# A cross-attention rebuilt on stacked operands, its score matmuls issued for two heads at a time

**Trace summary.** How to read it: one execution, slowest core, us unless ns; L and a number is a source line. 1 busy time by engine, 2 the same in 40 slices (tenths; PEclk the granted TensorE clock), 3 DMA queues, 4 the chain that set the end, 5 groups by cost and what they waited for, 6 DMA issues and landing times.

```text
span 373.4 us, 6332 instructions
## 1 busy us (share of the span) xinstructions
PE 335.7 (90%) x2260; PEld 205.6 (55%) x2260; DVE 260.2 (70%) x487; ACT 176.3 (47%) x365; POOL 134.8 (36%) x149
## 2 busy tenths in 40 slices
PE   4996999999768999999999999999977999999990
PEld 1471343335535455555555555554445788888880
DVE  1529899987365487889898989989665436444656
ACT  1121443333223376667676777786628334334320
POOL 2869999992221020212213122201163022222203
PEclk9998999999855699999999999999999999999996
DMA  8910000000110011222222222210000052111003
GB/s 265 370 58 2 0 2 1 2 1 2 28 28 20 11 29 32 73 72 73 54 60 63 74 72 69 68 38 4 1 2 1 4 193 90 58 56 58 1 0 112
DMA packets 14462, 20.00 MB, mean 54 GB/s; under 512 B 2008, under 2 KB 10968, under 8 KB 14304
## 3 DMA queue, kind: packets, MB, share of 16 engines
q1 hardware_dynamic: 14432, 19.61, 17.5%
HBM read 14.20 MB, written 1.08 MB: 41 GB/s over the span
## 4 chain that ended last, share of the span: by engine, by line
PE 64%; DVE 15%; POOL 12%; issue 4%; ACT 2%; DMA 1%; POOLq 0%; DVEq 0%; SPq 0%; ACTq 0%
PE bank L1080 13%; PE bank L987 9%; PE bank L956 8%; POOL a_masked L434 6%; PE bank L1110 6%; PE bank L1040 5%; DVE b_nmax L724 5%; PE bank L871 4%; POOL a_masked L448 4%; PE bank L1000 3%; PE bank L969 3%; DVE b_rope L748 2%; PE bank L1011 2%; PE bank L875 2%; PE bank L926 2%
## 5 line engine op out<-in xcount | busy, mean ns | idle before, releaser
L724 DVE TENSOR_REDUCE b_nmax<-bank 128x2 f32<-128x512 f32 x128 | 85.9, 682 | 27.7 <-PE bank L987 27.6
L553 ACT ACTIVATE x_px<-bank 128x512 f32<-128x512 f32 x128 | 76.0, 596 | 45.3 <-PE bank L1000 43.9
L987 PE MATMUL bank<-b_kmx,b_qx 64*128 64x512 f32 x128 | 65.2, 527 | 5.9 <-DVE b_nmax L724 5.7
L1000 PE MATMUL bank<-b_qx,b_kmx 64*128 64x256 f32 x256 | 64.9, 336 | 0.0
L1080 PE MATMUL bank<-b_hT,b_kmx 128*128 128x512 f32 x216 | 53.2, 396 | 0.0
L987 PEld LDWEIGHTS bank<-b_kmx,b_qx 64*128 64x128 f32 x128 | 24.1, 194 | 45.9 <-issue 32.6
L1080 PEld LDWEIGHTS bank<-b_hT,b_kmx 128*128 128x128 f32 x216 | 39.5, 188 | 8.4 <-DVE b_hT L771 0.4
L956 PE MATMUL bank<-x_px,b_vst 128*32 128x256 f32 x512 | 41.1, 394 | 1.1 <-ACT x_px L553 0.7
L1000 PEld LDWEIGHTS bank<-b_qx,b_kmx 64*128 64x128 f32 x256 | 38.7, 190 | 3.1 <-issue 2.0
L434 POOL TENSOR_TENSOR a_masked<-a_QT,b_con 128x1024 f32<-128x1024 f32 x16 | 37.5, 2365 | 0.4 <-PE bank L926 0.4
L1110 PE MATMUL bank<-b_kmx 128*128 128x256 f32 x216 | 28.7, 283 | 0.6 <-DVE b_kmx L810 0.6
(11 more groups left out here) (123 smaller groups left out, 540.6 us busy)
## 6 DMA issues: line engine op xcount, KB each, us to landing
b_kmx<-b_kstage SPq DMA_DIRECT2D x64, 64.0 KB, 2.0
f_wb<-wrows SPq DMA_DIRECT2D x8, 512.0 KB, 3.7
b_wgu<-in_wgu SPq DMA_DIRECT2D x9, 256.0 KB, 2.7
b_wdn<-in_wdn SPq DMA_DIRECT2D x9, 128.0 KB, 2.7
p_xT<-in_xT SPq DMA_DIRECT2D x2, 512.0 KB, 5.1
p_sel<-in_sel SPq DMA_DIRECT2D x1, 1024.0 KB, 9.4
b_x<-in_x SPq DMA_DIRECT2D x1, 1024.0 KB, 11.7
b_cx<-in_ctx SPq DMA_DIRECT2D x1, 1024.0 KB, 13.9
```

The lines of the kernel that those rows point to most:

```text
L553: a.activation(px[:, tb // 4, S2_HEAD[tb % 4]].rearrange("p c q -> p (c q)"), bank[:, 5 + t % 2, :], ACT.Exp, scale=float(XD) ** -0.5).the ...
L724: v.tensor_reduce(nmax[:, (k + 1) % 2, t // 4, (t // 2) % 2, 2 * (t % 2):2 * (t % 2) + 2], bank[:, 3 + t % 2, :].rearrange("p (h k) -> p h ...
L987: mm(bank[:, 3 + t % 2, :], qx[r, s, gr, P * c:P * c + P], kmx[r, s, 4 * gr + 2 * hp:4 * gr + 2 * hp + 2, :].rearrange("p h k -> p (h k)") ...
L1000: last = mm(bank[:, 5 + t % 2, D * c:D * c + D], kmx[r, s, 4 * gr + j, P * c:P * c + P], qx[r, s, gr, :], start=True, stop=True, skip_grou ...
```

**Starting point.**

- median of 3 runs: 372.98 us (370.75 to 373.19)
- the profiled execution: 375.23 us, span 373.4 us
- busy: PE, DVE, ACT, POOL: 335.7, 260.2, 176.3, 134.8 us
- mean granted TensorE clock: 0.951 of full speed

**Task.**

```python
q = split_heads(_proj(x, Wq, bq))          # x, c: (16, 64, 256)
k = split_heads(_proj(c, Wk, bk))
v = split_heads(_proj(c, Wv, bv))
q = _apply_rotary(q_emb, q)
k = _apply_rotary(k_emb, k)
scores = jnp.einsum('bhtc,bhsc->bhts', q, k) / math.sqrt(K_CH)   # (16, 8, 256, 256)
p_attn = jax.nn.softmax(scores, axis=-1)
out = jnp.einsum('bhts,bhsc->bhtc', p_attn, v)
...
x = _layernorm(x + _proj(out, Wo, bo), axis=-1)
```

**Change tried.** The selector matmuls, the staging copies and the DMA into `kmx` are gone. The rotated high and low parts of a pair are written to DRAM (`scr`), and three strided DMAs per sequence read them into `qk`, in which every head owns 32 rows. A first score tile is then one head's 256 queries by 256 keys over 31 rows, and a second score tile of the same position uses the same 32 rows. On TensorE the scores of two positions are issued one after the other, and the other work of both comes behind them. The division of the weighted values goes through TensorE transposes (`pvs`, `on_x`, `ont`) in place of VectorE's, the output projection is one matmul per pair, the bias of the values is folded into that of the output, and the factors of the norm and of the RMS norm are made on GpSimd and applied on ScalarE. The pipeline has one `x_step` fewer at its end.

```diff
-MAXROW = 24
-CREDIT = 32
+MAXROW = 31
...
+    scr = nc.dram_tensor("xscr", (2, P, 6, D), F32, kind="Internal").ap()
...
-        kmx = sb("kmx", [P, 4, XH, D], F32R)
-        qx = sb("qx", [P, 4, 2, D], F32R)
-        kstage = sb("kstage", [P, 2, 2, D], F32R)
...
+        qk = sb("qk", [P, 4, 2, 2, D], F32R)
...
-            x_step(B + 3, B + 3)
...
+                if k % 2 and valid(k, m, 3):
+                    n = pair_of(m, k, 3)
+                    sp.wait_ge(x_lo, done(2 * n + 1))
+                    sp.dma_start(scr[n % 2, :, 0:4], hilo[:, n % 2].bitcast(F32)).then_inc(x_scr, 16)
+                    sp.dma_start(scr[n % 2, :, 4:6], hilo[:, n % 2, 0:4:3].bitcast(F32)).then_inc(x_scr, 16)
...
+                    rows = scr[(b // 2) % 2, 64 * (b % 2):64 * (b % 2) + 64].rearrange("(g r) f q -> r g (f q)", g=2)
+                    for c, f in enumerate((4, 0, 2)):
+                        sp.dma_start(qk[c::4, s].rearrange("p g w q -> p g (w q)").bitcast(F32),
+                                     rows[:, :, D * f:D * f + 2 * D]).then_inc(x_qk[s], 16)
...
+                        wait_free(sc, x_y, n, 1)
+                        a.copy(ont[:], bank[:, 1, 0:D]).then_inc(x_onte, 1)
...
+                    if t == 4 and valid(k, m, -1):
+                        sc.wait_ge(x_pv, done(2 * (m - 1) + 1))
+                        wait_free(sc, x_tn, m - 1, 1)
+                        a.copy(pvs[:].rearrange("p g q -> p (g q)"), bank[:, 7, :]).then_inc(x_pvs, 1)
...
-                        v.transpose(tn[:, s].rearrange("p a b -> p (a b)"), bank[:, 7, :]).then_inc(x_n1, 1)
...
-                        v.transpose(onx[:, (k - 1) % 4].rearrange("p g q -> p (g q)"),
-                                    tn[:, s].rearrange("p a b -> p (a b)")).then_inc(x_norm, 1)
...
+                def scores(t):
                     if valid(k, m, 1):
-
-                        m1, s = m + 1, (k + 1) % 4
-                        gr, c, hp = t // 4, (t // 2) % 2, t % 2
+                        s, gr, j = (m + 1) % 4, t // 4, t % 4
+                        r = slice(XROW * j, XROW * j + MAXROW)
                         if t == 0:
-                            pe.wait_ge(x_stack[0], done(m1))
-                        if t < 2:
-                            wait_km(pe, m1, k + 1, t)
-                        pe.wait_ge(x_max, free(8 * m1 + t, 2))
-                        r = slice(64 * hp, 64 * hp + 64)
-                        mm(bank[:, 3 + t % 2, :], qx[r, s, gr, P * c:P * c + P],
-                           kmx[r, s, 4 * gr + 2 * hp:4 * gr + 2 * hp + 2, :].rearrange("p h k -> p (h k)"),
-                           start=True, stop=True).then_inc(x_s1, 1)
+                            pe.wait_ge(x_qk[s], 48 * ((m + 1) // 4 + 1))
+                        wait_free(pe, x_max, 8 * (m + 1) + t, 2)
+                        for c in range(2):
+                            last = mm(bank[:, 3 + t % 2, D * c:D * c + D], qk[r, s, gr, 0, P * c:P * c + P], qk[r, s, gr, 1, :],
+                                      start=True, stop=True, skip_group_check=True)
+                        last.then_inc(x_s1, 1)
                     mb, kb, tb = s2_tile(m, k, t)
                     if valid(kb, mb, 0):
-
-                        s, gr = kb % 4, tb // 4
-                        j = S2_HEAD[tb % 4]
-                        r = slice(64 * (j // 2), 64 * (j // 2) + 64)
+                        s, gr, j = mb % 4, tb // 4, (tb + 2) % 4
+                        r = slice(XROW * j, XROW * j + XROW)
                         if tb % 4 == 0:
                             wait_mrow(pe, mb, kb, gr)
-                        pe.wait_ge(x_exp, free(8 * mb + tb, 2))
+                        wait_free(pe, x_exp, 8 * mb + tb, 2)
                         for c in range(2):
-                            last = mm(bank[:, 5 + t % 2, D * c:D * c + D], kmx[r, s, 4 * gr + j, P * c:P * c + P], qx[r, s, gr, :],
+                            last = mm(bank[:, 5 + t % 2, D * c:D * c + D], qk[r, s, gr, 1, P * c:P * c + P], qk[r, s, gr, 0, :],
                                       start=True, stop=True, skip_group_check=True)
                         last.then_inc(x_s2, 1)
-                    if t == 7 and k % 2 and valid(k, m, -3):
-
-                        n = pair_of(m, k, -3)
-                        pe.wait_ge(x_norm, done(2 * n + 1))
-                        if valid(k, m, 2):
-                            pe.wait_ge(x_stack[1], done(m + 2))
-                        for gr in range(2):
-                            for b in range(2):
-                                last = mm(bank[64 * b:64 * b + 64, 1, 0:D], xwo[:, gr, :], onx[:, (k - 3 + b) % 4, gr, :],
-                                          start=gr == 0, stop=gr == 1, skip_group_check=True)
-                        last.then_inc(x_y, 1)
-                    if t == 0 and valid(k, m, -1):
-                        weighted_values(m - 1, k - 1, 0, 1)
+
+                def others(t):
                     if t == 1 and valid(k, m, 0):
                         maxima_rows(m, k, 1)
-                    if t == 2 and valid(k, m, 2):
-
...
-                            for gr in range(2):
-                                for part in range(2):
-                                    last = mm(bank[:, w, D * gr:D * gr + D], sel_r[:, ((w * 2 + b) * 2 + gr) * 2 + part, :],
-                                              hilo[:, slot, w, part, :], start=part == 0, stop=part == 1, skip_group_check=True)
-                            last.then_inc(x_spread[w], 1)
...
+                    if t == 1 and k % 2 and valid(k, m, -3):
+                        n = pair_of(m, k, -3)
+                        pe.wait_ge(x_onte, done(n))
+                        pe.wait_ge(bo_ready, 1)
+                        mm(bank[:, 1, 0:D], xwo[:], ont[:], start=True, stop=True).then_inc(x_y, 1)
+                    if t == 2 and k % 2 == 0 and valid(k, m, -4):
+                        n = pair_of(m, k, -4)
                         pe.wait_ge(x_h, done(n))
-                        if valid(k, m, 2):
-                            pe.wait_ge(x_stack[0], done(m + 2))
+                        pe.wait_ge(x_on, done(min(m - 2, B - 1)))
                         for c in range(2):
-                            last = nc.tensor.transpose(bank[:, 0, P * c:P * c + P], hx[:, u, P * c:P * c + P], K("ident"))
+                            last = nc.tensor.transpose(bank[:, 1, P * c:P * c + P], hx[:, n % 2, P * c:P * c + P], K("ident"))
                         last.then_inc(x_ht, 1)
-                    if t in (3, 4) and valid(k, m, -1):
-                        weighted_values(m - 1, k - 1, 1, t - 3)
+                    if t in (2, 4) and k % 2 == 0 and valid(k, m, 4):
+                        project(pair_of(m, k, 4), (t - 2) // 2)
+                    if t == 3 and valid(k, m, -1):
+                        weighted_values(m - 1, 1)
                     if t == 5 and valid(k, m, 1):
                         maxima_rows(m + 1, k + 1, 0)
-                    if k % 2 == 0 and valid(k, m, 4):
-                        for w, r in {4: ((0, 0),), 5: ((0, 1),), 6: ((1, 0),), 7: ((1, 1),)}.get(t, ()):
-                            project(m, k, w, r)
-                    if t == 7 and valid(k, m, 0):
-                        weighted_values(m, k, 0, 0)
+                    if t == 5 and valid(k, m, -1):
+                        pe.wait_ge(x_pvs, done(m - 1))
...
+                        for i in range(4):
+                            c, gr = i // 2, i % 2
+                            last = nc.tensor.transpose(bank[:, 1, P * i:P * i + P], pvs[:, gr, P * c:P * c + P], K("ident"))
+                        last.then_inc(x_tn, 1)
                     if t == 6 and k % 2 and valid(k, m, 1):
-
                         n = pair_of(m, k, 1)
-                        pe.wait_ge(x_cst, done(n))
                         pe.wait_ge(x_mte, done(2 * (m + 1)))
                         for c in range(2):
-                            last = mm(bank[:, 2, P * c:P * c + P], cst[:, P * c:P * c + P], xw[:, 4, :], start=True, stop=True,
+                            last = mm(bank[:, 2, P * c:P * c + P], cx[:, n, P * c:P * c + P], xw[:, 4, :], start=True, stop=True,
                                       skip_group_check=True)
                         last.then_inc(x_v, 1)
+                    if t == 7 and valid(k, m, 0):
+                        weighted_values(m, 0)
+                    if t == 7 and k % 2 == 0 and valid(k, m, -2):
+                        n = pair_of(m, k, -2)
+                        pe.wait_ge(x_on, done(2 * n + 1))
+                        for c in range(2):
+                            last = nc.tensor.transpose(bank[:, 1, P * c:P * c + P],
+                                                       on_x[:, n % 2, c].rearrange("p b h -> p (b h)"), K("ident"))
+                        last.then_inc(x_ont, 1)
+
+                for t in range(0, 8, 2):
+                    scores(t)
```

(166 more changed lines are left out.)

313 lines of the change are left out of this document (136 added, 177 removed).

**Estimate beforehand.** TensorE was taken as full between 130 and 250 us (19.6 of 20 us). Other work about 0.6 us a step less, scores about 1.0 more, net +0.3 to +0.4 over 16 steps, +6 us: 378 us, range 362 to 395.

**Effect.** Run time went up by 3.2%.

The changed kernel takes 384.99 us (median of four, 382.69 to 395.8) against 372.9 us. The ratio is 1.032, with a 95% interval of 1.025 to 1.039: slower.

A forecast was written before the change was run, and what follows sets the result against it.

The forecast's parts named there:

- the step: One of 16 cross-attention steps on TensorE: claimed net +0.3 to +0.4 us each, +6 us in all.
- the price of a pair of heads: Scores of two heads on TensorE: claimed 1.14 us against 0.88 before, about 1.0 us a step more.
- The prediction's own way to the other side: Two heads' strips run concurrently, pair some 0.6 us, steps 1 us or more shorter, about 357 us; faster overall 0.32.
- The selector matmuls: TensorE work removed by the change: claimed to save 1.14 us a step.
- The projection: Output projection on TensorE, 1.01 us per pair: claimed to become one matmul at about a third of that.
- the rest: TensorE's work that is not scores, removed matmuls against added transposes: claimed to fall by about 0.6 us a step.

**Why the prediction was right in its direction and wrong in its reason.**

The forecast was 378 us, 362 to 395, more likely slower than not. The kernel took 384.99 us against 372.9, so the direction and the range hold. That is luck in good part: the step became shorter where it was forecast longer, and the loss came from a clock that the forecast left out.

**The main cause is the rows of the score tiles, for the larger part by way of TensorE's clock.** The change gives every head 32 rows and lets the first and the second score tile of a position (one turn of the loop over t) use the same 32. Letting the second tile take the head two further on, one index and the same matmuls, gave 364.26 us against 375.26 us for the kernel before on that chip, 3% less, where the change as made took 3% more. In the profiled executions the time at half clock, by the mean granted clock, is 37 us before, 81 us with the change, and 40 us with that index.

**How much is the clock.** The change's profile is 17.6 us longer than that of the kernel with the index changed (382.4 against 364.8 us): 5.4 us up to the fourth sequence, 5.8 in the twelve sequences that follow, 6.4 in the tail up to the expert matmuls, and none in the experts. At full clock its step is 0.37 us longer (9.19 against 8.82), which is an estimated 6 us over 15 steps. The remaining 12 us, about two thirds, go with the 41 us more at half clock; this split is worked out, not measured. A run that held the clock and left all else alone isn't among these: filling TensorE's waits from step 3 of 16 on kept full clock from 137 to 294 us, but the added matmuls lengthened the step to 10.0 us and the time was 388.82 us. Filling from step 12 on alone gave 378.67 us.

**The step that failed: the price of a pair of heads.** The prediction said that the four score matmuls of a head run one after the other in their 32 rows, which holds, and that the next head overlaps them only at the seam, so that two heads take eight matmuls of 0.119 us and 0.19 for entering and leaving, 1.14 us. They took 0.67 us (0.44 and 0.23). The second head is nearly free: with the other work put back behind every single head, one alone took 1.15 us at half clock, against 1.17 for two together in the change. The sum that fits these runs counts only the fullest rows: 4 x 0.119 + 0.19 = 0.67 us here, 2 x 0.119 + 0.19 = 0.43 for the kernel before (0.44 measured per position) and for the different rows (0.41 per pair). The Trainium skill, "TensorE: Matmul & The Clock Gate", section "Part 3: Packing small matmuls — row/col tiling", says that matmuls placed in different 32x32 tiles of the array run concurrently; the trace agrees for tiles in different rows, with eight matmuls in 0.67 us over two strips and in 0.41 us over four.

**What followed from it.** The prediction had the step 0.3 to 0.4 us longer. At full clock it was 0.67 us shorter (9.86 to 9.19 us over the same six sequences). The prediction's own way to the other side, a pair at 0.6 us, is what happened to the pair; the time of 357 us that it put to it did not come: the steps fell by 0.67 us and not by 1 us or more, and nothing in it allowed for the clock. With the second tiles in different rows, where a pair takes 0.41 us, the time came near it, at 364.26 us.

**The clock wasn't in the sum.** TensorE's waits alone don't explain it. With the same rows and the other work behind every single head TensorE's records fill 226.79 of 236 us, and it had half clock throughout (467.52 us; the lowest run, 450.53 us, had 0.746 in the mean). With different rows and pairs TensorE is busy for less of the steady stretch, 89% against the change's 94%, at 0.97 there against 1.00, and yet has more clock in the whole run, 0.945 against 0.894: what it gains lies in the start, where half clock ends near 123 us in place of 137, and in the stretch around and behind the last first scores, where the change has half clock from 246 us on. Nor do the rows alone explain it: the change itself ran at 1.00 from 140 to 208 us, unused matmuls in TensorE's waits held full clock with the scores in the same rows, and with different rows and the other work behind every single head the start stayed at half clock until 148 us (381.71 us). What makes the clock fall isn't shown; shown is that the crowded rows cost clock when nothing is added. The Trainium skill, on the same page, section "HAM oscillation — how this bites in real kernels", tells of a clock that falls because of idle gaps between bursts of matmuls. The 236 us at half clock with hardly a gap are another case.

**Where the loss shows.** Up to the last row maximum the changed kernel is 1.65 us ahead (260.68 against 262.33 us): shorter steps pay for the dip at 208 us and for that from 246 us on. The tail to the expert matmuls takes 32.8 us in place of 24.4, at a clock of 0.58 to 0.80; with the different rows, at full clock up to its last few us, it takes 26.4. So some 2 us of the 8.4 can be the longer chain behind the last score (ScalarE's copies, ten small operations on GpSimd, the projection behind the residual matmuls), and 6 go with the scores' rows and the clock. The 24 expert matmuls take 7.75 us in place of 5.77, again at a lower clock; with the different rows they take 7.72, so these 2 us stay there.

**Other terms.** The selector matmuls (1.14 us a step) went as said. The projection became 0.70 us, not a third of 1.01. By the measured prices the scores are 0.84 us a step shorter (8 x 0.44 before, 4 x 0.67 after), and by the prediction's the rest is 0.6 us shorter, 1.4 us together where 0.67 was seen. Part of the difference went into TensorE's new waits, of up to 0.51 us for row maxima and 0.41 us for ScalarE's copy, since its busy share fell from 19.59 to 18.88 of 20 us; the remainder isn't accounted for.

**What to carry to other kernels.**

Count a set of small-row matmuls by its fullest rows: in these runs what lay in other rows ran beside it for next to nothing, and what lay in the same rows queued. Before a tile is cut to fewer rows, look at which matmuls are issued next to each other and choose their rows so that all of them are used; here that was one index and some 5%. And a step that gets shorter at full clock can still make a kernel slower: read the granted clock in the profile after each such change.

**What was unexpected of the hardware.**

TensorE stayed at half clock for 236 us in which its records fill 96% of the time, with 32-row scores of one head at a time between its other matmuls. Issuing two heads together, in other rows, brought the clock back for most of the way (0.894 in the mean against 0.714), and using all four strips brought it to 0.945 although TensorE then waited more. Unused matmuls in its waits held full clock too, with the rows as crowded as in the change. Eight matmuls of 256 columns in two strips took hardly longer than four in one (1.17 against 1.15 us at half clock).
